# A state-space block's prologue: two in-projection blocks in scan banks, silu and x-projection by block, tables and large loads ahead

**Trace summary.** How to read it: one execution, slowest core, us unless ns; L and a number is a source line. 1 busy time by engine, 2 the same in 40 slices (tenths; PEclk the granted TensorE clock), 3 DMA queues, 4 the chain that set the end, 5 groups by cost and what they waited for, 6 DMA issues and landing times.

```text
span 1322.3 us, 19385 instructions
## 1 busy us (share of the span) xinstructions
PE 1124.1 (85%) x4940; PEld 837.2 (63%) x4940; DVE 751.0 (57%) x815; ACT 526.0 (40%) x707; POOL 639.7 (48%) x472
## 2 busy tenths in 40 slices
PE   4667988788868877833999999999999999999994
PEld 2234555446444645533788888888888888888883
DVE  3789899887998699837324353442532534324321
ACT  3775655674667464322213232321321323213210
POOL 0399899898989799613023222321222322213221
PEclk8587777686878577855999999999999999999998
DMA  5333232522242224045314243242421524314310
GB/s 180 123 102 103 67 119 88 167 78 91 75 158 82 88 75 156 1 145 204 137 48 167 97 152 125 87 154 76 171 96 48 174 104 160 104 46 174 103 40 25
DMA packets 65445, 145.08 MB, mean 110 GB/s; under 512 B 8655, under 2 KB 11215, under 8 KB 65409
## 3 DMA queue, kind: packets, MB, share of 16 engines
q1 hardware_dynamic: 56368, 116.34, 25.9%
q0 software_dynamic: 9040, 28.32, 6.5%
HBM read 320.53 MB, written 18.35 MB: 256 GB/s over the span
## 4 chain that ended last, share of the span: by engine, by line
PE 52%; DVE 2%; DMA 1%; issue 0%; POOL 0%; ACT 0%; POOLq 0%; DVEq 0%
PE hp L1423 11%; PE hp L1422 10%; PE hp L1421 10%; PE yp L1421 5%; PE yp L1423 5%; PE yp L1422 5%; PE tp L1462 2%; PE xp L1415 1%; PE hp L1406 1%; PE yp L1470 1%; DMA work<-xln_dram,index 0%; DMA work<-out_dram,acc_index 0%; DMA out_dram<-work,out_index 0%; DVE R L1288 0%; POOL index L1034 0%
## 5 line engine op out<-in xcount | busy, mean ns | idle before, releaser
L266 POOL TENSOR_TENSOR ring<-du,bB 128x1024 f32<-128x1024 f32 x128 | 299.3, 2357 | 75.5 <-DVE du L610 52.4
L539 DVE TENSOR_TENSOR_SCAN ring<-dA,ring 128x512 f32<-128x512 f32 x256 | 295.7, 1202 | 17.7 <-ACT dA L349 11.1
L349 ACT ACTIVATE dA<-delta,Acol 128x512 f32<-128x512 f32 x256 | 172.3, 687 | 170.4 <-DVE ring L539 168.0
L1421 PE MATMUL hp<-w_hi,xT_hi 128*128 128x512 f32 x592 | 236.4, 399 | 0.9 <-DVE xT_lo L1318 0.9
L1423 PE MATMUL hp<-w_hi,xT_lo 128*128 128x512 f32 x592 | 236.3, 399 | 0.0
L1422 PE MATMUL hp<-w_lo,xT_hi 128*128 128x512 f32 x592 | 234.1, 395 | 0.0
L682 PEld LDWEIGHTS yT<-ident,ring 128*128 128x128 f32 x1024 | 146.7, 172 | 97.3 <-issue 76.9
L663 PE MATMUL Cb<-xdbl,ident 48*128 48x512 f32 x176 | 126.9, 808 | 87.9 <-DVE ring L545 87.8
L682 PE MATMUL yT<-ident,ring 128*128 128x128 f32 x1024 | 172.9, 332 | 10.7 <-POOL ring L275 10.7
L1339 DVE TENSOR_TENSOR work<-hp,work 128x512 f32<-128x512 f32 x74 | 51.1, 690 | 229.3 <-PE hp L1423 226.2
L1058 POOL COPY out_index<-out_tab 128x1 uint32 x37 | 6.7, 181 | 355.0 <-DVE work L1325 355.0
(11 more groups left out here) (180 smaller groups left out, 1408.6 us busy)
## 6 DMA issues: line engine op xcount, KB each, us to landing
stage<-in_L_ffn_w_kernel_dram SPq DMA_DIRECT2D x160, 1024.0 KB
stage<-in_L_ffn_wo_kernel_dram SPq DMA_DIRECT2D x78, 1024.0 KB
bB<-bcs SPq DMA_DIRECT2D x64, 512.0 KB, 3.6
bC<-bcs SPq DMA_DIRECT2D x40, 256.0 KB, 4.4
xall<-in_x_dram SPq DMA_DIRECT2D x1, 4096.0 KB, 14.8
xln_dram<-xlnb SPq DMA_DIRECT2D x4, 1024.0 KB, 6.9
out_dram<-xall SPq DMA_DIRECT2D x4, 1024.0 KB, 9.1
ctx_rows<-in_ctx_dram SPq DMA_DIRECT2D x4, 512.0 KB, 5.5
```

What stands on the lines that cost most here:

```text
L266: g_.tensor_tensor(ring[:, q % RING, :].rearrange("p (e l) -> p e l", e=2), dub(b, h * 2 * L, 2 * L).rearrange("p (e l) -> p e l", e=2), B ...
L349: a_.activation(dA[r % SB][:, :], db(b, eb * L, L), ACT.Exp, scale=Acol[:, eb, n:n + 1]).then_inc(exp_done, 1)
L539: v_.tensor_tensor_scan(o, dA[r % SB][:, :], o, 0.0, ALU.mult, ALU.add).then_inc(scan_done, 1)
L1421: t_.matmul(bank[:, :], a_hi[:, k, :], b_hi[:, b, :], start=(start and k == ks[0]), stop=False)
```

**Timings so far.**

| what | value |
|---|---|
| median of three runs (lowest to highest) | 1330.68 us (1323.72 to 1347.05) |
| the profiled execution, its span | 1325.02 us, 1322.3 us |
| busy: PE, DVE, POOL, ACT | 1124.1, 751.0, 639.7, 526.0 us |
| granted TensorE clock: 0 to 14, 14 to 31, 31 to 48, 48 to 56.3 us | 1.00, 0.86, 0.60, 0.50 |
| the same: 56.3 to 630 us, 630 us to the end | 0.73, 0.99 |
| TensorE busy: 56.3 to 630 us, 630 us to the end | 420.0, 673.7 us |

**Reference program.**

```python
x = jnp.einsum('ed,bld->bel', in_proj_w, hidden_states)
xc = ...                                   # causal convolution over 4 steps
u = jax.nn.silu(xc + conv_b[None, :, None])
x_dbl = jnp.einsum('ke,bel->bkl', x_proj_w, u)
dt_lo = x_dbl[:, :DR]
Bm = x_dbl[:, DR:DR + DS]
Cm = x_dbl[:, DR + DS:]
delta = jax.nn.softplus(jnp.einsum('er,brl->bel', dt_proj_w, dt_lo) + dt_proj_b[None, :, None])
...
state = state * dA + (d_t * u_t)[..., None] * B_t[:, None, :]
...
x = x + _L0_xattn_ref(ctx_1024, _layernorm(x, axis=-1), ...)
```

**Change tried.** All of it lies in what the first sequence does before its scans; the functions for later sequences keep their waits, renumbered.

- The load of the in-projection weights has a semaphore of its own, and the first context is loaded right after it, ahead of the eight small loads. Weight transposes, context transposes and in-projection come ahead of the transposes of the x-projection and dt weights.
- Blocks 2 and 3 of the first in-projection go to `dA[0]` and `dA[1]` and no longer to the two shared banks.
- Silu takes one block of u at a time, and x-projection waits for one block at a time.
- The activation tables of Silu and Exp are loaded by instructions of their own. Both Abs of the first softplus come ahead of its Exp, both Relu after it.
- VectorE's `bn_aggr` moves behind the first `du`; its `bn_stats` stays where it was.

```diff
-        USES = ["W0", "W1", "XPT", "DTT"]
-        USES += [f"{n}.0" for n in ("T0", "T1", "X0", "X1", "X2", "X3", "XP", "DT0", "DT1", "DT2", "DT3")]
+        USES = ["W0", "W1", "T0.0", "T1.0", "X0.0", "X1.0", "XPT", "DTT"]
+        USES += [f"{n}.0" for n in ("XP", "DT0", "DT1", "DT2", "DT3")]
...
+        def x_bank(b, eb):
+
+            return dA[eb - 2] if b == 0 and eb > 1 else bank(USE[f"X{eb}.{b}"])
...
         def _(sp):
...
+            sp.dma_start(w_rows, in_proj_w.rearrange("(e p) d -> p e d", p=P)).then_inc(w_in, 16)
+            load_ctx(0)
             sp.dma_start(xp_rows, x_proj_w).then_inc(small_in, 16)
...
-            load_ctx(0)
             sp.dma_start(xall[:, :, :], x.rearrange("b (t p) d -> p (b t) d", p=P)).then_inc(x_in, 16)
...
         def _(act):
...
+            def silu_u_first(ebs):
+                for eb in ebs:
+                    act.wait_ge(*x_free(0, eb))
+                    last = a_.activation(ub(0, eb * L, L), ub(0, eb * L, L), ACT.Silu)
+                    last.then_inc(u_part, 1)
...
+            def dt_abs_first():
+                for e in range(2):
+                    k = USE[f"DT{e}.0"]
+                    act.wait_ge(filled[k % 2], nth(k))
+                    a_.activation(spy[:, e * L:(e + 1) * L], bank(k)[:, :], ACT.Abs, bias=dtb[:, e:e + 1]).then_inc(abs_part, 1)
+                act.wait_ge(abs_part, 2)
+                act.sem_inc(abs_done, 1)
+
+            def dt_relu_first():
+                for e in range(2):
+                    k = USE[f"DT{e}.0"]
+                    a_.activation(db(0, e * L, L), bank(k)[:, :], ACT.Relu, bias=dtb[:, e:e + 1]).then_inc(freed[k % 2], 1)
...
-            act.wait_ge(small_in, 16 * 9)
+            copy_use(wT[:, 0, :], "W0", lambda t: t[:, :])
+            copy_use(wT[:, 1, :], "W1", lambda t: t[:, :])
+            ctx_T(0)
+            act.wait_ge(small_in, 16 * 8)
             act.wait_ge(ident_ok, 2)
             a_.activation(Acol[:, :, :], Acol[:, :, :], ACT.Exp).then_inc(act_step, 1)
-            copy_use(wT[:, 0, :], "W0", lambda t: t[:, :])
-            copy_use(wT[:, 1, :], "W1", lambda t: t[:, :])
+            for eb in range(EB):
+                tap(0, eb)
+            a_.preload_act_table(ACT.Silu)
+            silu_u_first((0, 1))
             copy_use(xpT[:, :, :].rearrange("p e k -> p (e k)"), "XPT", lambda t: t[:, 0:EB * (DR + 2 * DS)])
             copy_use(dtT[:, :], "DTT", lambda t: t[0:DR, :])
+            silu_u_first((2, 3))
+            a_.preload_act_table(ACT.Exp)
             act.wait_ge(act_step, 1)
             a_.activation(Acol[:, :, :], Acol[:, :, :], ACT.Copy, scale=-1.0).then_inc(consts_ok, 1)
             for eb in range(EB):
                 last = a_.activation(diagD[:, eb, :], ident[:, :], ACT.Identity, scale=Dp[:, eb:eb + 1])
             last.then_inc(diag_ok, 1)
-
-            ctx_T(0)
-            for eb in range(EB):
-                tap(0, eb)
-            silu_u(0)
             x_dbl(0)
-            dt_half(0, 0)
+            dt_abs_first()
             soft(0, 0)
+            dt_relu_first()
             soft_log(0, 0)
+            a_.preload_act_table(ACT.Exp)
             dt_half(0, 1)
...
         def _(dve):
...
-            dve.wait_ge(dve_step, 1)
-            for t in range(NT):
-                last = v_.bn_aggr(mv1[:, t, :], st1[:, t, :])
-            last.then_inc(stats1, 1)
             loss(0, 0)
...
             v_.tensor_tensor(dub(0, 0, 2 * L), db(0, 0, 2 * L), ub(0, 0, 2 * L), ALU.mult).then_inc(du_ready, 1)
+            dve.wait_ge(dve_step, 1)
+            for t in range(NT):
+                last = v_.bn_aggr(mv1[:, t, :], st1[:, t, :])
+            last.then_inc(stats1, 1)
...
         def _(pe):
...
             def x_proj(b):
                 o, done = use(f"XP.{b}")
-                pe.wait_ge(u_ready, b + 1)
+                if b > 0:
+                    pe.wait_ge(u_ready, b)
                 for eb in range(EB):
+                    if b == 0:
+                        pe.wait_ge(u_part, eb + 1)
                     last = t_.matmul(o[0:DR + 2 * DS, :], xpT[:, eb, :], ub(b, eb * L, L), start=(eb == 0), stop=(eb == EB - 1))
                 last.then_inc(done, 1)
...
-            pe.wait_ge(small_in, 16 * 9)
+            pe.wait_ge(w_in, 16)
...
+            ctx_T(0)
+            in_proj(0, range(EB))
+            pe.wait_ge(small_in, 16 * 8)
             o, done = use("XPT")
...
-            ctx_T(0)
-            in_proj(0, range(EB))
             x_proj(0)
```

More of the change, by code:

```diff
@@ L85, in mamba_block @@
         pp = [ctx.enter_context(nc.psum_tensor(f"pp{i}", [P, L], fp32)) for i in range(2)]
+        w_in = sem("w_in")
         x_in, ctx_loaded, small_in = sem("x_in"), sem("ctx_loaded"), sem("small_in")
@@ L97, in mamba_block @@
         x1_out = sem("x1_out")
+        x0_full, x0_free, u_part, abs_part = sem("x0_full"), sem("x0_free"), sem("u_part"), sem("abs_part")
         conv_step = [sem(f"conv_step{i}") for i in range(2)]
@@ L124, in bank, with x_full, x_free @@
             return pp[k % 2]
+        def x_bank(b, eb):
+            return dA[eb - 2] if b == 0 and eb > 1 else bank(USE[f"X{eb}.{b}"])
+        def x_full(b, eb):
+            if b == 0 and eb > 1:
+                return x0_full, eb - 1
+            return filled[USE[f"X{eb}.{b}"] % 2], nth(USE[f"X{eb}.{b}"])
+        def x_free(b, eb):
+            if b == 0 and eb > 1:
+                return x0_free, eb - 1
+            return freed[USE[f"X{eb}.{b}"] % 2], nth(USE[f"X{eb}.{b}"])
         def nth(k):
@@ L161, in _, with load_ctx @@
         def _(sp):
-            sp.dma_start(w_rows, in_proj_w.rearrange("(e p) d -> p e d", p=P)).then_inc(small_in, 16)
+            def load_ctx(b):
+                if b > 0:
+                    sp.wait_ge(freed[USE[f"T1.{b - 1}"] % 2], nth(USE[f"T1.{b - 1}"]))
+                sp.dma_start(ctx_rows[:, :, :], ctx_in[b, :, :].rearrange("(t p) d -> p t d", p=P)).then_inc(ctx_loaded, 16)
+            sp.dma_start(w_rows, in_proj_w.rearrange("(e p) d -> p e d", p=P)).then_inc(w_in, 16)
+            load_ctx(0)
             sp.dma_start(xp_rows, x_proj_w).then_inc(small_in, 16)
@@ L170, in _ @@
             sp.dma_start(gate[:, :, :], gate_w.rearrange("(e p) n -> p e n", p=P)).then_inc(small_in, 16)
[L172 to L175, removed]
             def store_bc(b):
@@ L290, in times_u @@
                 pool.wait_ge(delta_ready, b * 2 + i + 1)
-                pool.wait_ge(u_ready, b + 1)
+                if b > 0:
+                    pool.wait_ge(u_ready, b)
+                else:
+                    pool.wait_ge(u_part, EB)
                 g_.tensor_tensor(dub(b, i * 2 * L, 2 * L), db(b, i * 2 * L, 2 * L), ub(b, i * 2 * L, 2 * L),
@@ L355, in tap @@
             def tap(b, eb):
-                k = USE[f"X{eb}.{b}"]
-                act.wait_ge(filled[k % 2], nth(k))
-                a_.activation(ub(b, eb * L, L), bank(k)[:, :], ACT.Identity, scale=convw[:, eb, DC - 1:DC],
+                act.wait_ge(*x_full(b, eb))
+                a_.activation(ub(b, eb * L, L), x_bank(b, eb)[:, :], ACT.Identity, scale=convw[:, eb, DC - 1:DC],
                               bias=convb[:, eb:eb + 1]).then_inc(tap_done, 1)
@@ L402, in dt_half @@
                 act.sem_inc(abs_done, 1)
+            def dt_abs_first():
[9 more added lines that the diff above has]
+                    a_.activation(db(0, e * L, L), bank(k)[:, :], ACT.Relu, bias=dtb[:, e:e + 1]).then_inc(freed[k % 2], 1)
+                for e in range(2):
+                    k = USE[f"DT{e}.0"]
+                    act.wait_ge(freed[k % 2], nth(k))
+                act.sem_inc(relu_done, 1)
             def soft(b, i):
@@ L555, in conv @@
                         o = ub(b, eb * L + j, L - j)
-                        last = v_.scalar_tensor_tensor(o, bank(k)[:, 0:L - j], convw[:, eb, DC - 1 - j:DC - j], o, ALU.mult, ALU.add)
-                        last.then_inc(conv_step[eb % 2] if j < DC - 1 else freed[k % 2], 1)
+                        last = v_.scalar_tensor_tensor(o, x_bank(b, eb)[:, 0:L - j], convw[:, eb, DC - 1 - j:DC - j], o, ALU.mult, ALU.add)
+                        last.then_inc(conv_step[eb % 2] if j < DC - 1 else x_free(b, eb)[0], 1)
             def loss(b, i):
@@ L608, in _ @@
             dve.wait_ge(delta_ready, 1)
-            dve.wait_ge(u_ready, 1)
+            dve.wait_ge(u_part, EB)
             v_.tensor_tensor(dub(0, 0, 2 * L), db(0, 0, 2 * L), ub(0, 0, 2 * L), ALU.mult).then_inc(du_ready, 1)
+            dve.wait_ge(dve_step, 1)
+            for t in range(NT):
+                last = v_.bn_aggr(mv1[:, t, :], st1[:, t, :])
+            last.then_inc(stats1, 1)
             for b in range(NB):
@@ L698, in in_proj @@
                 for eb in ebs:
-                    o, done = use(f"X{eb}.{b}")
+                    o, done = (dA[eb - 2], x0_full) if b == 0 and eb > 1 else use(f"X{eb}.{b}")
                     for i in range(KB):
```

**Predicted.** The serial chain to the first scan was taken as the bound, with VectorE's statistics its limit afterwards. First scan near 39 us, 17 us earlier, from a median of 1330.68 us gave 1308 to 1314 us: 1311 us predicted, range 1302 to 1319.

**After the run.** Run time went down by 1.2%.

The changed kernel took 1308.3 us, the median of three runs (1305.46 to 1316.78), against 1330.68 us before (1323.72 to 1347.05). The ratio is 0.9878, with a 95% interval of 0.9842 to 0.9914; it counts fast runs alone and so is not the quotient of the two medians. The profiled execution has a span of 1303.7 us, 18.6 us under the one before. The medians lie 22.4 us apart, but the median of before lies above four other executions of that kernel (1323.72, 1324.09, 1325.02 and 1326.67 us), so the 18.6 us are the better measure of the change.

The account below looks back on a forecast made before the run.

Parts of the forecast that it names:

- a microsecond won in the prologue is a microsecond off the end: Before the first scan nothing overlaps and afterwards engines work as before, so time won there comes off the end.
- The strongest way to no gain: Scan stage: a clock some 4% lower for starting earlier returns the 17 us, ending at 1331 us.
- The sum: Prologue: in-projection near 9 us, convolution's end near 21.5, loss about 31.5, first scan near 39, 17 us earlier.
- the last term: From the loss to the first scan: the 7.5 us stay nearly as they are.
- the statistics on VectorE are the limit afterwards: Ahead of the loss: statistics of x start near 22 us, end near 31.5 us, the limit by about a microsecond.
- ScalarE's branch: After the convolution: silu and x-projection run block by block, so the loss could start near 30.5 us.
- Most of x-projection's 6.19 us: Between convolution and loss: running silu and x-projection block by block removes most of this time.

**Why the prediction was right.**

**The main cause.** The kernel became faster because everything ahead of the first scan takes 38.39 instead of 56.27 us, and the rest of the kernel is unchanged: the scan stage takes 573.87 against 574.57 us. Of the 17.88 us, about 4.3 us are TensorE's clock, which no longer falls in two waits; the other 13.6 us, by subtraction, are overlap and earlier loads. With idle TensorE merely kept busy in the kernel before, by multiplications nobody uses, the way from in-projection to the first scan shortened by 4.27 us. In the changed kernel the two stretches behind those waits shortened by 4.36 us, the second pair of in-projection's blocks from 5.40 to 3.60 us and x-projection from 6.19 to 3.63 us.

**That a microsecond won in the prologue is a microsecond off the end: right.** In seven of the eight profiled kernels (before, changed, and six with one thing altered) the first scan starts between 38.4 and 56.3 us, and what follows takes 1265.3 to 1268.2 us. The strongest way to no gain was that the scan stage gets a clock 4% lower for starting earlier and returns all 17 us. In the profiled execution of the changed kernel that did not happen: the stage was granted 0.73 before and after. Such a clock does occur, in some executions: with the statistics of two sequences left out, the stage was granted 0.70 and took 583.85 us, about 10 us and not 17 more. Over its whole span that kernel had a clock of 0.859, and so had the timed run of the changed kernel at 1316.78 us, against 0.873 in its other two. That starting earlier brings it about is not shown; five other kernels with an early first scan did not have it.

**The sum: right, to a microsecond at each step, in part by luck.** In-projection was put at 9 us and started at 8.92; the convolution was put at 21.5 us and ended at 20.75; the statistics of x were to end at 31.5 us and ended at 30.84; the loss (VectorE's first step of the softplus) was to start at 31.5 us and did at 30.76; the first scan was put at 39 us and came at 38.39. The forecast of 1311 us stands against a measured 1308.3 us. Two things were luck. The sum took every block of in-projection at the fast pace, 3.67 us for two; three of five profiles of the same instructions took 5.49 to 5.93 us for the first two, which puts the first scan about 2.4 us later. And the last term, from the loss to the first scan, came out although its reason was wrong, as told below.

**What the parts are worth.** With one part put back in the changed kernel, and what TensorE's pace added ahead of that part taken out, the first scan moved back by 3.2 us for the place of the context's load, by 8.65 us for blocks 2 and 3 in the shared banks, by 5.2 us for one silu over four blocks, and by 0.5 us for the table loads. The second and third include the clock that a longer wait costs, so the four need not add up to 17.88 us; of the first, a slower pace behind the later load may belong to it too, up to 6.1 us in all. The earlier start of the weight transposes, the new order of Abs and Relu, and the place of `bn_aggr` were not tried alone.

**That the statistics on VectorE are the limit afterwards: wrong.** They were said to lead ScalarE's branch by about a microsecond, and the 7.5 us from the loss to the first scan were to stay nearly as they are. The loss does wait for the statistics. But two steps later VectorE adds the logarithm, and that addition waits for ScalarE: Ln ends at 33.26 us and the addition starts at 33.36 us. With the statistics of two of the four sequences left out the loss started 1.01 us earlier, VectorE then stood idle for 1.18 us, and the first scan was at 38.45 instead of 38.39 us. The step that failed is that the stretch from the loss to the first scan hangs on the loss alone. In the four kernels in which the loss was held back by less than 0.1 us that stretch took 8.69 or 8.70 us, for the two Relu that the change put behind the Exp, and the table load for Ln behind them (29.57 to 32.19 us in the changed kernel), now lie between. In the changed kernel it took 7.63 us, close to the 7.5 us foretold, only because the statistics held the loss back by 1.1 us (29.66 to 30.76 us): the two branches end almost level, the subtraction on VectorE at 33.23 us and Ln on ScalarE at 33.26 us.

**The share of the clock was missing.** Most of x-projection's 6.19 us was to vanish by overlap. But x-projection itself takes 3.63 us now: of the 6.34 us won between the end of the convolution and the copy of x-projection's result, 2.56 us are pace. TensorE stood idle for 2.10 us before it and kept the full clock; before the change it stood idle for 7.64 us and found half the clock, 1.2 instead of 2.4 GHz: the granted clock was 0.50 from 30 to 34.6 us. The second pair of in-projection's blocks, which the sum took at the fast pace without a word on the clock, is the other such stretch (granted 0.68 before, 1.00 after). With one silu over four blocks put back, an idle time of 5.45 us gave 6.26 us again. The Trainium skill says the same in "TensorE: Matmul & The Clock Gate", section "HAM oscillation — how this bites in real kernels": long idle gaps of TensorE put it back to the half clock, and the work after the gap starts slow. The trace agrees, with 3.63 us after the gap of 2.10 us and 6.26 us after that of 5.45 us.

**What to carry to other kernels.**

Follow a serial prologue as one chain to the first instruction of the steady stage, and carry each branch through to the last join: here the join that counted, VectorE's addition of the logarithm, was two steps behind the one that had been looked at. A wait of TensorE in such a chain costs more than its length, since what follows it may run at half pace; taking the wait away (a free bank, work block by block) wins both. When only a few microseconds are at stake, read stretches that begin behind the edit, since the same instructions ahead of it can differ by 2 us from one execution to the next.

**What the runs showed of the hardware.**

**The same instructions ran at two paces from one execution to the next.** Five of these kernels give TensorE the same instructions up to the end of the first pair of in-projection's blocks: the changed one, and those with half the statistics, without tables loaded ahead, with one silu over four blocks, and with blocks 2 and 3 in the shared banks. The pair took 3.67, 3.67, 5.68, 5.93 and 5.49 us, and the context's transposes just before it 1.55, 1.64, 1.94, 1.94 and 1.94 us. TensorE had worked since 4.75 to 4.78 us in all of them. So about 2.4 us of the changed kernel's prologue were decided by the execution: the profiled one ran at the faster pace, and at the slower one its first scan would come near 40.8 us (38.39 + 2.4, an estimate from the ends of the convolution, 2.39 and 2.64 us later without tables ahead and with one silu). The Trainium skill says in "TensorE: Matmul & The Clock Gate", section "What's actually happening", that the clock's switch does not keep step with the start of a kernel and that its point therefore varies by about 0.5 us. Two paces for one program agree with the first. The spread is larger here: the fast pace was there by 8.9 us in two of these executions and came between 12.9 and 14.2 us in the other three.

**The granted clock read 1.00 while matmuls ran at half pace.** In the kernel with one silu over four blocks, two stretches of TensorE (busy time, granted clock, DMA share, GB/s):

```profile
9.00:14.00 5.00, 4.70 (x6) 1.00 0.99 341
14.00:19.00 5.00, 4.72 (x12) 1.00 1.05 394
```

And its weight loads at the border of the two:

```profile
12.85 0.34 PEld L747 LDWEIGHTS pp<-ctxT,wT 128*128 128x128 f32 x1 [0.52 <-issue]
13.70 0.27 PEld L747 LDWEIGHTS pp<-ctxT,wT 128*128 128x128 f32 x1 [0.52 <-issue]
14.21 0.19 PEld L747 LDWEIGHTS pp<-ctxT,wT 128*128 128x128 f32 x1 [0.24 <-issue]
14.64 0.19 PEld L747 LDWEIGHTS dA<-ctxT,wT 128*128 128x128 f32 x1 [0.24 <-issue]
```

The starts are 0.85 us apart, then 0.51 and 0.43 us: the pace of 1.2 GHz, then that of 2.4 GHz, while the column says full clock in both. (In the kernel before, the same loads started 0.85 us apart from 23.20 to 25.76 us, where the column says 0.50.) So at the start of an execution the pace is read from the times of the instructions, not from the column. In "TensorE: Matmul & The Clock Gate", section "Seeing it yourself", the Trainium skill warns that recorded clock events are not to be trusted singly; this agrees.
